# A decoder's second layer on two samples: sample 0's recurrence beside sample 1's attention, and a PE filler that waits for the first hidden maximum

## The chip, the cores and the metric

The kernel runs on all 8 cores of one Trainium2 chip; each core takes two of the sixteen samples ("sample 0" and "sample 1" of the core) and no core waits for another. The metric is the device time of the slowest core in microseconds (us). PE is the matrix engine (TensorE), DVE the vector engine, ACT the scalar engine, POOL GpSimd, SP the queue that issues DMAs.

## The reference

Two decoder layers with normalisation behind each step, on x of 16 x 128 tokens x 512 features. Only the second layer is touched:

```python
x = _layernorm(x + _L1_attn_ref(x, Wq, bq, Wk, bk, Wv, bv, Wo, bo))    # 16 heads of 32
x = _layernorm(x + _L1_xattn_ref(16, 128, 512, w, u, x, ctx_2048))     # a recurrence over tokens
x = _layernorm(x + _L1_ffn_ref(x, w1, w2))                             # 512 -> 2048 -> 512, quantised
# the recurrence, by token, k = x, v = ctx:
#   y = (A p + E v) / (A q + E);   p, q, o = A2 p + E2 v, A2 q + E2, max(w + o, k)
# the last step: both matmuls on rows quantised to 8 bits by the row's largest magnitude
```

## The kernel before

`second_layer` runs after the first layer and the weight quantisation, from about 312 us of the span on. For each engine there is a generator `sample(b)` with a step for each part of the layer, and `yield` gives each part a name. `take_turns` runs the two generators of an engine against each other in the order of the table `ORDER`, so this table alone decides how the steps of sample 0 and sample 1 alternate on PE, DVE, ACT and POOL. Within an engine all instructions run in that order; between engines they wait on semaphores.

The parts of a sample, in order, with the tiles that name them in rows: products `q` and `k` (PE, L1643; DVE adds the bias into `qT_before` and `kT_no`); `scores` (PE L1680, DVE mask L1962 and maximum L1965); `weights` (ACT, 16 exponentials of 128x128, L1796); `values` (PE L1634, DVE into `v`); `turned` (PE transposes the four weight tiles, drained by DVE for sample 0 and by ACT for sample 1); `weigh` and `spread` (PE L1702, L1709) and the product `oT_out` (DVE L1986); `output` (PE L1634, DVE `x`); `norm4`. Then the recurrence: `keys` (PE turns x, ACT copies `kk`), the running maximum `on` (a DVE scan, L2001), exponents on ACT, the scans `qn` and `pn` (L2017, L2021), `terms` (three DVE products L2025 to L2028, and PE sums each pair by turning, L1726), `quotient` (DVE reciprocal L2031 and the products behind it), `norm5` and the quantised row `xq` (L2048). Then the hidden layer: `turn5` (PE turns `xq`, ACT drains it to `xqT`), `up` (PE, four banks of 512, L1634 with `w1q`; DVE evicts at L2054, ACT applies the gelu at L1835), `big0` to `big3` (DVE maxima `hmax`, L2059, steps `hm0` to `hm3`), `round` and `bound` (ACT L1842, DVE L2075), `down` (PE, L1755) and the tail (DVE L2086 to L2097).

PSUM is eight banks, four for each sample. `keep_busy(n)` is n matmuls of 128 columns on a constant into sample 1's fourth bank; nobody reads them. In the kernel before, 16 of them stand on PE behind `up` of sample 0, and 4 behind `down` of sample 0.

Of the kernel before, what the change touches and what calls it, by code (L numbers as in the profile page):

```python
# [908 lines left out]
def thought(nc, dram, W, x2, last, xT, half, ident, identb, d1, d2, d1_in, d2_in, early, early_in, second_in, tw, attention):  # L909
# [6 lines left out]
    with ExitStack() as ctx:  # L916
# [360 lines left out]
        def _(dve):  # L1277
# [191 lines left out]

PARTS = ("row mix mixed mixed_norm norm3 products products2 products3 queries keys1 scores scores3 weights values summed turned inverse weigh spread output norm4 keys running exponents "
         "differences states states2 terms quotient norm5 turn5 up up1 up2 up3 big0 big1 big2 big3 biggest "
         "round round1 round2 round3 bound bound1 bound2 bound3 quantise down scaled norm6").split()
ORDER = [("row", 0), ("mix", 0), ("mixed", 0), ("mixed_norm", 0), ("row", 1), ("norm3", 0), ("products", 0), ("mix", 1)]
ORDER += [("products2", 0), ("mixed", 1), ("mixed_norm", 1), ("norm3", 1), ("products3", 0), ("queries", 0), ("keys1", 0)]
ORDER += [("products", 1), ("queries", 1), ("scores", 0), ("products2", 1), ("products3", 1), ("keys1", 1), ("scores3", 0)]
ORDER += [("scores", 1), ("scores3", 1), ("weights", 0), ("weights", 1), ("values", 0), ("summed", 0), ("turned", 0), ("values", 1)]
ORDER += [("summed", 1), ("inverse", 0), ("turned", 1), ("weigh", 0), ("inverse", 1), ("spread", 0), ("weigh", 1), ("spread", 1)]
ORDER += [("output", 0)]  # L1480
ORDER += [("norm4", 0), ("output", 1), ("keys", 0), ("running", 0), ("norm4", 1), ("exponents", 0), ("keys", 1), ("running", 1)]
ORDER += [("differences", 0), ("exponents", 1), ("states", 0), ("differences", 1), ("states2", 0), ("terms", 0), ("states", 1)]
ORDER += [("quotient", 0), ("states2", 1), ("terms", 1), ("norm5", 0), ("turn5", 0), ("quotient", 1)]
ORDER += [("up", 0), ("up1", 0), ("norm5", 1), ("turn5", 1), ("up2", 0), ("up3", 0)]
ORDER += [(part, 0) for part in PARTS[PARTS.index("big0"):PARTS.index("round2")]]
ORDER += [("up", 1), ("bound", 0), ("up1", 1), ("round2", 0), ("bound1", 0), ("up2", 1), ("big0", 1), ("bound2", 0), ("round3", 0)]
ORDER += [("up3", 1), ("big1", 1), ("bound3", 0), ("big2", 1), ("quantise", 0), ("big3", 1), ("biggest", 1), ("down", 0)]
ORDER += [(part, 1) for part in PARTS[PARTS.index("round"):PARTS.index("down")]]
ORDER += [("scaled", 0), ("norm6", 0), ("down", 1), ("scaled", 1), ("norm6", 1)]


# [13 lines left out]
def second_layer(nc, dram, W, x2_ob, mix, causal, ident, identb, second_in, attention, wqk_in, wvo_in, ctx_in):  # L1505
# [4 lines left out]
    with ExitStack() as ctx:  # L1510
# [6 lines left out]
        def sem(name):  # L1517
# [101 lines left out]
        def _(pe):  # L1619
# [33 lines left out]
            def sample(b):  # L1653
# [3 lines left out]
                def block_of(tile):  # L1657
                    return lambda c: tile[:, c * 128:(c + 1) * 128]
# [28 lines left out]
                for j in range(4):  # L1687
                    pe.wait_ge(scalar_did.sem, scalar_did.at(0, f"exp{j}"))
                    turn(bank[j], f"p{j}", of_hidden(p_h[b], j))
                yield "inverse"  # L1690
# [54 lines left out]
                for n in TILES[b]:  # L1745
                    pe.wait_ge(done.sem, done.at(0, f"hq{n}"))
# [3 lines left out]
                for tiles in (TILES[b][:3], TILES[b][3:]):  # L1750
                    for part, own, cols in (("ya", ka, slice(0, HALF)), ("yb", kb, slice(HALF, D))):
# [26 lines left out]
        def _(act):  # L1778
# [5 lines left out]
            def sample(b):  # L1784
# [14 lines left out]
                yield "turned"  # L1799
                if b:  # L1800
                    for j in range(4):
                        drain(bank[j], f"p{j}", of_hidden(pT_hq[b], j))
                yield "spread"
                drain(k1, "inv", heads[b][:])
# [13 lines left out]
                for c in range(NC):  # L1818
                    op = act.activation(kept[:, c, 1:T1], of_chunk(qT_before[b][:], c), ACT.Exp, bias=ww[:, c:c + 1])
                op.then_inc(*mine.did("a2"))  # L1820
                act.wait_ge(done.sem, done.at(0, "e2"))
                act.activation(current(new), chunks(heads[b][:]), ACT.Exp).then_inc(*mine.did("e2"))
                yield "differences"
# [34 lines left out]
        @block.gpsimd  # L1858
        def _(pool):
            pool.memset(magic[:], MAGIC)  # L1860
            pool.memset(power[:], -0.5)
            pool.tensor_copy(of_head[:], ident[0:H1, 0:H1].rearrange("p (h o) -> p h o", o=1).to_broadcast([H1, H1, D1]))\
                .then_inc(heads_table, 1)

            def tables():

                for b in range(B):
                    pool.memset(vv[b][:, :, 0:1], 0.0)
                    pool.memset(kk_[b][:, :, 0:1], NEVER)
                pool.memset(decay[:, :, 0:1], NEVER)  # L1870
                pool.tensor_copy(current(decay), per_feature(ww)).then_inc(set_up, 1)

            def sample(b):
                done, mine = vector[b], gpsimd[b]

                def deviation(n, eps):
                    reciprocal_deviation(pool, done.sem, done.at(0, "moments" + n.replace("f", "")), mine, 0, st[b][:, 7:8],
                                         rs[b][:], power[:], eps, tick, "eps" + n, "rstd" + n)

                yield "mix"  # L1880
                deviation("f", 1e-6)
                yield "mixed_norm"
                deviation("3", 1e-5)
                yield "weights"
# [12 lines left out]

        @block.vector
        def _(dve):
# [3 lines left out]
            def sample(b):  # L1903
# [53 lines left out]
                for j in range(4):  # L1957
# [8 lines left out]
                yield "values"  # L1966
                dve.wait_ge(k3.filled, k3.full(0, "v"))
                dve.tensor_tensor(v1[b][:, 0:D], k3.t[:], bv, ALU.add).then_inc(k3.drained, 1)
# [54 lines left out]
                dve.wait_ge(scalar_did.sem, scalar_did.at(0, "now"))  # L2023
                after("q")
                dve.tensor_tensor(chunks(kT_no[b][:]), chunks(a), previous(qn[b]), ALU.mult).then_inc(*mine.did("aq"))  # L2025
                dve.tensor_tensor(chunks(x3T_uk[b][:]), chunks(e), current(vv[b]), ALU.mult).then_inc(*mine.did("ev"))
# [4 lines left out]
                dve.reciprocal(heads[b][:], k2.t[:]).then_inc(k2.drained, 1)  # L2031
                dve.wait_ge(k1.filled, k1.full(0, "num"))
                dve.wait_ge(k2.drained, k2.read(0, "den"))
                dve.tensor_tensor(r, k1.t[:], heads[b][:], ALU.mult).then_inc(k1.drained, 1)
# [175 lines left out]
```

## Time and profile before

| what | value |
|---|---|
| runs, device time | 436.06, 455.44, 457.15 us, median 455.44 us |
| profiled execution, device time | 434.73 us |
| its span, slowest core (core 2) | 432.8 us |
| spans of the eight cores | 429.2 to 432.8 us |
| time around the span | 434.73 - 432.8 = 1.9 us |
| busy share over the span | PE 87%, DVE 59%, ACT 43%, POOL 23% |
| mean granted PE clock | 0.959 to 0.961 |

The span is the stretch from a core's first to its last instruction. The shares are means over the two layers, and say little of the last 118 us, where the change is.

### The profile page before, as it was taken

Reading aid. Unit: us, or ns where it says so; the run is one execution under the profiler, and the core shown is the slowest. Engines: PE = TensorE matmul, PEld = TensorE weight load, DVE = VectorE, ACT = ScalarE, POOL = GpSimd, SP = SyncE. Lnnn points to the kernel's source line nnn. Section 1 sums busy time; section 2 is a strip of 40 time slices with the busy share of each in tenths; the row PEclk is TensorE's granted clock in tenths of the full one; section 3 lists DMA queues with packets and bytes.
Section 4 is the critical chain, followed back from the end, with each engine's and each line's share of the span. In section 5 each row is a group of like instructions: output and inputs, shape, how many; then the busy total and the mean of one; then the engine's idle time right before and its main releaser. Section 6 shows DMA issues by size and latency. Waiting matters only on the chain. (4 is left out here: it accounts for less than half of the span.)

```text
span 432.8 us, 6940 instructions; the slowest of 8 cores (429.2 to 432.8 us)
## 1 busy us (share of the span) xinstructions
PE 376.1 (87%) x2538; PEld 241.4 (56%) x2540; DVE 254.0 (59%) x570; ACT 185.0 (43%) x503; POOL 97.6 (23%) x176
## 2 busy tenths in 40 slices
PE   5989999999699999999999899999889796358492
PEld 5668777766235444544444375666579562357271
DVE  0133533342448666657775147988464936899955
ACT  2322513133037664655666263554322931802640
POOL 1101111112104443242524024343330202010001
PEclk9899999999989999999999999999999999589967
DMA  7999100000079993000000026671760000000001
GB/s 182 274 240 351 39 0 2 0 0 2 0 226 307 256 357 145 1 2 0 2 1 2 1 92 241 212 233 64 160 271 2 2 2 0 0 1 2 0 2 48
DMA packets 9448, 40.23 MB, mean 93 GB/s; under 512 B 1972, under 2 KB 3144, under 8 KB 6856
## 3 DMA queue, kind: packets, MB, share of 16 engines
q1 hardware_dynamic: 8584, 39.63, 29.6%
q8 instruction: 21, 0.34, 0.3%
q10 hardware_dynamic: 832, 0.17, 0.3%
q14 instruction: 11, 0.09, 0.1%
HBM read 39.26 MB, written 0.53 MB: 92 GB/s over the span
## 5 line engine op out<-in xcount | busy, mean ns | idle before, releaser
L892 POOL TENSOR_SCALAR px<-px,xsum 128x512 f32<-128x512 f32 x64 | 43.1, 692 | 73.2 <-DVE xsum L794 72.9
L729 ACT ACTIVATE px<-xs,xmax 128x512 f32<-128x512 f32 x48 | 32.6, 687 | 26.0 <-DVE xmax L789 26.0
L789 DVE TENSOR_REDUCE xmax<-xs 128x1 f32<-128x512 f32 x48 | 30.1, 683 | 17.5 <-PE xs L638 17.5
L646 PEld LDWEIGHTS xt<-identf,px 128*128 128x128 f32 x256 | 28.8, 141 | 19.6 <-issue 16.6
L646 PE MATMUL xt<-identf,px 128*128 128x128 f32 x256 | 34.5, 276 | 2.6 <-ACT pT L723 2.5
L638 PE MATMUL xs<-kx,qx 64*128 64x512 f32 x96 | 32.2, 625 | 0.5 <-ACT qx L739 0.3
L404 ACT ACTIVATE pa<-pa,amax 128x128 f32<-128x128 f32 x32 | 12.4, 390 | 45.9 <-DVE amax L473 45.9
L661 PE MATMUL xo<-pT,vx 128*64 128x512 f32 x128 | 30.8, 604 | 0.9 <-DVE x L819 0.9
L307 PE MATMUL y<-wo,oaT 128*128 128x512 f32 x64 | 29.0, 596 | 0.8 <-DVE oaT L481 0.8
L500 POOL TENSOR_SCALAR pa<-pa,ainv 128x128 f32<-128x128 f32 x32 | 11.3, 372 | 74.9 <-DVE ainv L477 74.9
L799 DVE COPY pT<-xt 128x512 f32<-128x512 f32 x32 | 22.0, 686 | 6.4 <-PE xt L646 5.9
L723 ACT ACTIVATE pT<-xt 128x512 f32<-128x512 f32 x32 | 19.3, 602 | 9.4 <-PE xt L646 9.4
L96 POOL TENSOR_SCALAR rstd<-moments 128x1 f32<-128x1 f32 x10 | 4.0, 404 | 83.9 <-DVE moments L1914 54.1
L638 PEld LDWEIGHTS xs<-kx,qx 64*128 64x128 f32 x96 | 10.6, 185 | 20.4 <-issue 19.8
L481 DVE COPY oaT<-ot 128x512 f32<-128x512 f32 x8 | 5.5, 691 | 23.6 <-PE ot L295 23.6
L307 PEld LDWEIGHTS y<-wo,oaT 128*128 128x128 f32 x64 | 11.5, 190 | 12.6 <-issue 11.5
L661 PEld LDWEIGHTS xo<-pT,vx 128*64 128x64 f32 x128 | 8.1, 136 | 15.9 <-issue 15.6
L638 PE MATMUL gate_bank<-kx,qx 64*128 64x512 f32 x32 | 16.5, 596 | 0.0
L426 DVE COPY kT<-pr 128x512 f32<-128x512 f32 x8 | 5.5, 692 | 18.3 <-PE pr L252 18.3
L1643 PE MATMUL bank<-x3T_uk,d 128*128 128x128 f32 x128 | 15.0, 277 | 0.7 <-ACT x3T_uk L1782 0.7
L1184 PE MATMUL up<-d,tT 128*32 128x256 f32 x256 | 15.5, 382 | 0.0
L1643 PEld LDWEIGHTS bank<-x3T_uk,d 128*128 128x128 f32 x128 | 14.5, 192 | 1.0 <-ACT x3T_uk L1782 0.9
(356 smaller groups left out, 843.7 us busy)
## 6 DMA issues: line engine op xcount, KB each, us to landing
d<-dram_d_in SPq DMA_DIRECT2D x2, 4096.0 KB, 30.3
early_w_rows<-dram_w_in SPq DMA_DIRECT2D x4, 1024.0 KB, 24.2
w_rows<-dram_w_in SPq DMA_DIRECT2D x4, 1024.0 KB, 6.7
wo<-dram_wo_in SPq DMA_DIRECT2D x1, 3072.0 KB, 29.8
rows<-dram_rows_in SPq DMA_DIRECT2D x1, 1280.0 KB, 28.7
wo<-dram_wo_in SPq DMA_DIRECT2D x1, 1024.0 KB, 16.3
early_square<-dram_agg_in SPq DMA_DIRECT2D x1, 1024.0 KB, 6.6
gate<-dram_gate_in SPq DMA_DIRECT2D x1, 1024.0 KB, 21.4
```

What stands on the lines that cost most here:

```text
L307: mm = pe.matmul(y[b].t[:], oaT[:, b, h, :], wo[:, h, :], start=(h == 0), stop=(h == H0 - 1))
L404: ex = act.activation(tile, tile, ACT.Exp, bias=amax[:, u % 2, j:j + 1], accum_out=asum[:, u % 2, j:j + 1])
L638: pe.matmul(bank.t[:], q[own(e), u % 2, i * 128:(i + 1) * 128], k[own(e), u % 2, :], start=True, stop=True)\
L646: mm = pe.transpose(xt[e].t[:, m * 128:(m + 1) * 128], px[:, t % 4, e, m * 128:(m + 1) * 128], ident[:])
L661: mm = pe.matmul(xo.t[own(e), :], v[:, b, m, n:n + DX], pT[:, u % 2, e, m, :], start=(m == 0), stop=(m == 3))
L723: act.activation(pT[:, u % 2, 0, :, i * 128:(i + 1) * 128], xt[0].t[:].rearrange("p (m q) -> p m q", m=4), ACT.Copy)\
L729: act.activation(px[:, t % 4, e, :], bank.t[:], ACT.Exp, bias=xmax[:, t % 4, e:e + 1], accum_out=xsum[:, t % 4, e:e + 1]).then_inc(bank.dr ...
L789: dve.tensor_reduce(xmax[:, t % 4, e:e + 1], bank.t[:], X, ALU.max, negate=True).then_inc(x_max[e], 1)
L799: dve.tensor_copy(pT[:, u % 2, 1, :, i * 128:(i + 1) * 128], xt[1].t[:].rearrange("p (m q) -> p m q", m=4))\
L892: pool.tensor_scalar(tile, tile, xinv[:, t % 4, e:e + 1], 1.0, ALU.mult, ALU.mult).then_inc(x_norm[e], 1)
L1184: mm = pe.matmul(up[i][n * PAD:(n + 1) * PAD, 0:HALF], tT[:, c, :], d1[:, c, n * D + i * HALF:n * D + (i + 1) * HALF], start=(c == 0), sto ...
L1643: mm = pe.matmul(bank.t[:, m * 128:(m + 1) * 128], w[:, c, m * 128:(m + 1) * 128], xT[:, c * 128:(c + 1) * 128], start=(c == 0), stop=(c = ...
```

## The change

The table `ORDER` is written anew, and six parts are cut in two so that it can place their halves: `values`/`valued` (the matmul and the DVE addition), `turned`/`turned2` on PE and ACT, `exponents`/`exponents2` and `changes` on ACT, `terms`/`terms2`, `sums` on PE, and `quotient`/`quotient2`. POOL's addition for sample 1 becomes the part `biased`, and POOL's tables of the recurrence are made with sample 0. Sample 0's values go to the third bank of sample 1, which is free then. The fillers move: 10 instead of 16, ahead of the turn of sample 1's `xq`, behind a wait for sample 0's first hidden maximum (`hm0`); the 4 behind `down` go. No arithmetic changes.

```diff
-ORDER += [("scores", 1), ("scores3", 1), ("weights", 0), ("weights", 1), ("values", 0), ("summed", 0), ("turned", 0), ("values", 1)]
+ORDER += [("scores", 0), ("scores3", 0), ("weights", 0), ("values", 0), ("valued", 0), ("products", 1), ("queries", 1)]
...
-                     "vT s2 p2 attended den xq h2 t2" if b else "vT s2 p2 it0 attended den xq h2 t2",
-                     "x3T s3 v p3 h3 t3 ya" if b else "x3T s3 v p3 it1 h3 t3"))] for b in range(B)]
+                     "vT v0 s2 p2 attended den xq h2 t2" if b else "vT s2 p2 it0 attended den xq h2 t2",
+                     "x3T s3 v1 p3 h3 t3 ya" if b else "x3T s3 p3 it1 h3 t3"))] for b in range(B)]
...
-                by_token(k3, "v", block_of(x3T_uk[b]), lambda c: wv[:, c, :])
+                by_token((banks[1][2], k3)[b], f"v{b}", block_of(x3T_uk[b]), lambda c: wv[:, c, :])
...
                 yield "turn5"
+                if b:
+                    pe.wait_ge(k3.drained, k3.empty(0, "h3"))
+                    pe.wait_ge(vector[0].sem, vector[0].at(0, "hm0"))
+                    keep_busy(10)
                 pe.wait_ge(done.sem, done.at(0, "bound"))
                 turn(k2, "xq", xq[b][:])
...
-                if b == 0:
-                    free = banks[1][3]
-                    pe.wait_ge(free.drained, free.empty(0, "h3"))
-                    keep_busy(16)
...
-                if b == 0:
-                    free = banks[1][3]
-                    pe.wait_ge(free.drained, free.read(0, "h3"))
-                    keep_busy(4)
...
-                if b == B - 1:
+                if b == 0:
                     tables()
```

On DVE, in the recurrence, the kernel before alternates the two samples. In its rows `on_1` is the running maximum of sample 1, and `qn_0` and `pn_0` are the scans of sample 0:

```order
L2001 SCALAR_TENSOR_TENSOR on_1<-decay,kk_1 128x516
L2003 MEMSET p_h_1 128x4 x2
L2011 TENSOR_TENSOR kT_no_0<-x3T_uk_0,on_0 128x512
L2007 TENSOR_TENSOR qT_before_1<-on_1 128x512
L2008 TENSOR_TENSOR heads_1<-kk_1,on_1 128x512
L2017 SCALAR_TENSOR_TENSOR qn_0<-p_h_0 128x516
L2011 TENSOR_TENSOR kT_no_1<-x3T_uk_1,on_1 128x512
L2019 TENSOR_TENSOR v1_0<-p_h_0,vv_0 128x516
L2021 SCALAR_TENSOR_TENSOR pn_0<-p_h_0,v1_0 128x516
```

The same engine in the changed kernel, from the product `oT_out_1` of sample 1's attention to `on_1`:

```order
L1986 TENSOR_TENSOR oT_out_1<-bank0_1,heads_1 128x512
L2017 SCALAR_TENSOR_TENSOR qn_0<-p_h_0 128x516
L2019 TENSOR_TENSOR v1_0<-p_h_0,vv_0 128x516
L2021 SCALAR_TENSOR_TENSOR pn_0<-p_h_0,v1_0 128x516
L1990 TENSOR_TENSOR x1<-bank2_1,x1 128x512
L1911 BN_STATS moments1_1<-x1 128x6
L1913 BN_AGGR moments1_1<-moments1_1 128x2
L2025 TENSOR_TENSOR kT_no_0<-p_h_0,qn_0 128x512
L1995 TENSOR_SCALAR x1<-x1,moments1_1,rstd1_1 128x512
L2027 TENSOR_TENSOR x3T_uk_0<-p_h_0,vv_0 128x512
L2029 TENSOR_TENSOR qT_before_0<-p_h_0,pn_0 128x512
L2001 SCALAR_TENSOR_TENSOR on_1<-decay,kk_1 128x516
```

All of sample 0's scans and terms now stand ahead of `on_1`, between the attention steps of sample 1. On PE, at the start of the hidden layer, the kernel before has:

```order
L1634 MATMUL bank3_0<-w1q,xqT_0 128x512 x4
L1651 MATMUL bank3_1<-identf 128x128 x16
L1626 MATMUL bank2_1<-identb,xq_1 128x128 x4
L1634 MATMUL bank0_1<-w1q,xqT_1 128x512 x4
```

and the changed kernel:

```order
L1631 MATMUL bank3_0<-w1q,xqT_0 128x512 x4
L1648 MATMUL bank3_1<-identf 128x128 x10
L1623 MATMUL bank2_1<-identb,xq_1 128x128 x4
L1631 MATMUL bank0_1<-w1q,xqT_1 128x512 x4
```

The filler stands at the same place in the row of instructions and is shorter; what differs besides is its wait, which the order doesn't show. On ACT, in both kernels, the drain of sample 1's `xq` stands ahead of sample 0's third and fourth gelu; in the changed kernel:

```order
L1778 ACTIVATE xqT_0<-bank2_0 128x512
L1834 ACT_TABLE_LOAD
L1834 ACTIVATE p_h_0<-p_h_0 128x512 x2
L1778 ACTIVATE xqT_1<-bank2_1 128x512
L1834 ACTIVATE p_h_0<-p_h_0 128x512 x2
```

These five rows keep their places; only the line numbers moved.

## Rows read from the trace of the kernel before

**Rows 1.** Cores: span and mean granted clock of PE.
```profile
core 2: 432.8 us, clock 0.959
core 3: 429.2 us, clock 0.961
```

**Rows 2.** Window of core 2: stretch, length, busy time by engine, clock, DMA.
```profile
370.00:378.00 8.00, 3.04 (x12) 2.78 (x13) 7.96 (x13) 6.69 (x14) 0.00 (x0) 0.50 0.00 0
```

**Rows 3.** Timeline, attention of sample 1: start, us, instruction, idle time before it.
```profile
339.08 0.69 DVE L1962 SCALAR_TENSOR_TENSOR p_h<-bank,causal 128x512 f32<-128x512 f32 x1 [0.21 <-PE bank L1680]
356.24 0.69 DVE L1986 TENSOR_TENSOR oT_out<-bank,heads 128x512 f32<-128x512 f32 x1 [1.40 <-ACT heads L1782]
369.70 1.23 DVE L2001 TENSOR_TENSOR_SCAN on<-decay,kk 128x516 f32<-128x516 f32 x1 [1.80 <-ACT kk L1809]
```

**Rows 4.** Timeline, what the attention costs PE (a fp32 product has two records).
```profile
326.26 5.52 PE L1643 MATMUL bank<-x3T_uk,d 128*128 128x128 f32 x48
328.25 0.69 DVE L1955 TENSOR_TENSOR kT_no<-bank,columns 128x512 f32<-128x512 f32 x1 [2.06 <-PE bank L1643]
331.71 1.17 PE L1680 MATMUL bank<-kT_no,qT_before 32*128 32x128 f32 x32
339.02 3.70 PE L1634 MATMUL bank<-d,x3T_uk 128*128 128x512 f32 x8
```

**Rows 5.** Groups on ACT, 334 to 356 us: instruction, count | busy, mean ns | idle before.
```profile
L1796 ACT ACTIVATE p_h<-p_h,pmax 128x128 f32<-128x128 f32 x32 | 12.3, 387 | 6.0 <-DVE pmax L1965 6.0
...
L1782 ACT ACTIVATE pT_hq<-bank 128x512 f32<-128x512 f32 x4 | 2.1, 603 | 3.0 <-PE bank L1626 3.0
```

**Rows 6.** Timeline, DVE in the recurrence behind on_1, and POOL beside a scan.
```profile
364.27 1.23 DVE L2001 TENSOR_TENSOR_SCAN on<-decay,kk 128x516 f32<-128x516 f32 x1
364.55 0.94 POOL L96 TENSOR_SCALAR rstd<-moments 128x1 f32<-128x1 f32 x1 [2.61 <-DVE moments L1914]
...
370.88 0.68 DVE L2011 TENSOR_TENSOR kT_no<-x3T_uk,on 128x512 f32<-128x512 f32 x1
372.68 1.22 DVE L2017 TENSOR_TENSOR_SCAN qn<-p_h 128x516 f32<-128x516 f32 x1
376.28 0.67 DVE L2025 TENSOR_TENSOR kT_no<-p_h,qn 128x512 f32<-128x512 f32 x1
```

**Rows 7.** Timeline, PE behind pauses, and its filler (16 matmuls, 32 records).
```profile
373.98 2.04 PE L1726 MATMUL bank<-identf,p_h 128*128 128x128 f32 x8 [6.15 <-ACT p_h L1829]
387.60 2.08 PE L1726 MATMUL bank<-identf,kT_no 128*128 128x128 f32 x8 [5.10 <-DVE kT_no L2025]
396.41 3.73 PE L1651 MATMUL bank<-identf 128*128 128x128 f32 x32
```

**Rows 8.** Timeline, from sample 1's xq to sample 0's four hidden maxima.
```profile
401.09 0.43 DVE L2048 TENSOR_SCALAR xq<-heads 128x512 bf16<-128x512 f32 x1
401.44 1.40 DVE L2054 SCALAR_TENSOR_TENSOR p_h<-bank,quant_scales,s 128x512 f32<-128x512 f32 x2
402.01 0.60 ACT L1782 ACTIVATE xqT<-bank 128x512 bf16<-128x512 bf16 x1 [2.62 <-PE bank L1626]
402.51 1.14 ACT L1835 ACTIVATE p_h<-p_h 128x512 f32<-128x512 f32 x2
402.76 2.46 DVE L2059 TENSOR_REDUCE hmax<-p_h 128x1 f32<-128x512 f32 x4
```

**Rows 9.** Timeline, the end: down of sample 0, the last quantised tile, the tail.
```profile
412.47 6.39 PE L1755 MATMUL bank<-w2q,pT_hq 128*128 128x256 bf16 x32
416.31 0.43 DVE L2075 TENSOR_SCALAR pT_hq<-p_h 128x512 bf16<-128x512 f32 x1 [0.28 <-ACT p_h L1842]
420.67 3.72 PE L1755 MATMUL bank<-w2q,pT_hq 128*128 128x256 bf16 x32
421.13 0.47 DVE L2086 SCALAR_TENSOR_TENSOR oT_out<-bank,quant_scales,s 128x256 f32<-128x256 f32 x1
429.81 0.55 DVE L2097 TENSOR_SCALAR oT_out<-oT_out,moments,rstd 128x512 f32<-128x512 f32 x1 [1.05 <-POOL rstd L98]
```

More of the change, by code:

```diff
@@ L1468 @@
 H1, D1 = 16, 32
-PARTS = ("row mix mixed mixed_norm norm3 products products2 products3 queries keys1 scores scores3 weights values summed turned inverse weigh spread output norm4 keys running exponents "
-         "differences states states2 terms quotient norm5 turn5 up up1 up2 up3 big0 big1 big2 big3 biggest "
-         "round round1 round2 round3 bound bound1 bound2 bound3 quantise down scaled norm6").split()
 ORDER = [("row", 0), ("mix", 0), ("mixed", 0), ("mixed_norm", 0), ("row", 1), ("norm3", 0), ("products", 0), ("mix", 1)]
-ORDER += [("products2", 0), ("mixed", 1), ("mixed_norm", 1), ("norm3", 1), ("products3", 0), ("queries", 0), ("keys1", 0)]
@@ L1477 @@
-ORDER += [("products", 1), ("queries", 1), ("scores", 0), ("products2", 1), ("products3", 1), ("keys1", 1), ("scores3", 0)]
-ORDER += [("scores", 1), ("scores3", 1), ("weights", 0), ("weights", 1), ("values", 0), ("summed", 0), ("turned", 0), ("values", 1)]
-ORDER += [("summed", 1), ("inverse", 0), ("turned", 1), ("weigh", 0), ("inverse", 1), ("spread", 0), ("weigh", 1), ("spread", 1)]
-ORDER += [("output", 0)]
-ORDER += [("norm4", 0), ("output", 1), ("keys", 0), ("running", 0), ("norm4", 1), ("exponents", 0), ("keys", 1), ("running", 1)]
@@ L1482 @@
[L1482 to L1486, printed above, removed]
@@ L1487 @@
-ORDER += [("up3", 1), ("big1", 1), ("bound3", 0), ("big2", 1), ("quantise", 0), ("big3", 1), ("biggest", 1), ("down", 0)]
-ORDER += [(part, 1) for part in PARTS[PARTS.index("round"):PARTS.index("down")]]
+ORDER += [("products2", 0), ("mixed", 1), ("mixed_norm", 1), ("products3", 0), ("norm3", 1), ("queries", 0), ("keys1", 0)]
+ORDER += [("scores", 0), ("scores3", 0), ("weights", 0), ("values", 0), ("valued", 0), ("products", 1), ("queries", 1)]
+ORDER += [("summed", 0), ("turned", 0), ("turned2", 0), ("products2", 1), ("inverse", 0), ("products3", 1), ("keys1", 1)]
@@ new lines @@
+ORDER += [("weigh", 0), ("spread", 0), ("scores", 1), ("scores3", 1), ("weights", 1), ("output", 0), ("values", 1), ("valued", 1)]
+ORDER += [("biased", 1), ("norm4", 0), ("summed", 1), ("turned", 1), ("keys", 0), ("turned2", 1), ("running", 0), ("exponents", 0)]
+ORDER += [("inverse", 1), ("differences", 0), ("weigh", 1), ("spread", 1), ("exponents2", 0), ("changes", 0), ("states", 0), ("states2", 0)]
+ORDER += [("output", 1), ("terms", 0), ("norm4", 1), ("terms2", 0), ("keys", 1), ("sums", 0), ("running", 1), ("exponents", 1), ("exponents2", 1)]
@@ new lines @@
+ORDER += [("differences", 1), ("changes", 1), ("quotient", 0), ("states", 1), ("states2", 1), ("quotient2", 0), ("terms", 1), ("terms2", 1), ("sums", 1)]
+ORDER += [("norm5", 0), ("turn5", 0), ("quotient", 1), ("up", 0), ("quotient2", 1), ("up1", 0), ("norm5", 1), ("turn5", 1)]
+ORDER += [("up2", 0), ("up3", 0), ("big0", 0), ("big1", 0), ("big2", 0), ("big3", 0), ("biggest", 0), ("round", 0), ("round1", 0)]
+ORDER += [("up", 1), ("bound", 0), ("round2", 0), ("up1", 1), ("bound1", 0), ("round3", 0), ("up2", 1), ("bound2", 0), ("up3", 1)]
@@ L1489 @@
+ORDER += [("bound3", 0), ("big0", 1), ("big1", 1), ("big2", 1), ("quantise", 0), ("big3", 1), ("biggest", 1), ("down", 0)]
+ORDER += [("round", 1), ("round1", 1), ("round2", 1), ("bound", 1), ("bound1", 1), ("bound2", 1), ("bound3", 1), ("quantise", 1)]
 ORDER += [("scaled", 0), ("norm6", 0), ("down", 1), ("scaled", 1), ("norm6", 1)]
@@ L1684, in sample @@
                 pe.wait_ge(wvo_in, 3 * 16)
-                by_token(k3, "v", block_of(x3T_uk[b]), lambda c: wv[:, c, :])
+                by_token((banks[1][2], k3)[b], f"v{b}", block_of(x3T_uk[b]), lambda c: wv[:, c, :])
                 yield "turned"
                 for j in range(4):
+                    if j == 2:
+                        yield "turned2"
                     pe.wait_ge(scalar_did.sem, scalar_did.at(0, f"exp{j}"))
@@ L1731, in sample @@
                                        (done.sem, done.at(0, "aq"), kT_no[b])))
+                yield "sums"
                 turned_sum(k1, "num", ((done.sem, done.at(0, "ev"), x3T_uk[b]), (done.sem, done.at(0, "ap"), qT_before[b])))
                 yield "turn5"
+                if b:
+                    pe.wait_ge(k3.drained, k3.empty(0, "h3"))
+                    pe.wait_ge(vector[0].sem, vector[0].at(0, "hm0"))
+                    keep_busy(10)
                 pe.wait_ge(done.sem, done.at(0, "bound"))
@@ L1801, in sample @@
                     for j in range(4):
+                        if j == 2:
+                            yield "turned2"
                         drain(bank[j], f"p{j}", of_hidden(pT_hq[b], j))
@@ L1820, in sample @@
                 op.then_inc(*mine.did("a2"))
+                yield "exponents2"
                 act.wait_ge(done.sem, done.at(0, "e2"))
                 act.activation(current(new), chunks(heads[b][:]), ACT.Exp).then_inc(*mine.did("e2"))
-                yield "differences"
+                yield "changes"
                 past, now = past_and_now(b)
@@ L1883, in sample @@
                 deviation("3", 1e-5)
-                yield "weights"
+                yield "biased" if b else "weights"
                 pool.wait_ge(done.sem, done.at(0, "max3"))
                 pool.tensor_tensor(base[b][:], res[b][:], bo, ALU.add).then_inc(*mine.did("x3b"))
-                if b == B - 1:
+                if b == 0:
                     tables()
@@ L1965, in sample @@
                     dve.tensor_reduce(pmax[b][:, 4 * j:4 * j + 4], tile, X, ALU.max, negate=True).then_inc(*mine.did(f"max{j}"))
-                yield "values"
-                dve.wait_ge(k3.filled, k3.full(0, "v"))
-                dve.tensor_tensor(v1[b][:, 0:D], k3.t[:], bv, ALU.add).then_inc(k3.drained, 1)
+                yield "valued"
+                own = (banks[1][2], k3)[b]
+                dve.wait_ge(own.filled, own.full(0, f"v{b}"))
+                dve.tensor_tensor(v1[b][:, 0:D], own.t[:], bv, ALU.add).then_inc(own.drained, 1)
                 yield "summed"
@@ L2031, in sample @@
                 dve.reciprocal(heads[b][:], k2.t[:]).then_inc(k2.drained, 1)
+                yield "quotient2"
                 dve.wait_ge(k1.filled, k1.full(0, "num"))
```

1 line of the change is left out of this document (added).

## The prediction

> **What bounds the kernel now.** I read the cores first: the slowest spans 432.8 us at a mean clock of 0.959, the fastest 429.2 at 0.961 [rows 1], so all do the same work and differ in how long PE runs at its lower level. The change begins at 312 us; nothing ahead of it moves. Then I read the stretches. Through sample 1's attention PE and DVE wait for each other in turn; from 370 us on the recurrence is DVE's alone: 7.96 of 8.00 us busy, with PE at half clock [rows 2]. So two things set the end: DVE's queue between the running maximum `on_1` at 369.70 [rows 3] and sample 1's `xq`, which ends at 401.52 (401.09 + 0.43, [rows 8]), and behind it the hidden layer, where one wait hands over to the next. The new order must shorten the first and must not lengthen the second.
>
> **The attention, part by part.** All times of the changed kernel below are estimates, set out on the clock of the profiled core 2.
> The bias of sample 0's keys is added at 328.25 in both orders, until 328.94, but `scores` of sample 0 start only at 331.71, behind products of sample 1 [rows 4]. Now they start at once, 3 us earlier. Behind them PE has to do, before `scores` of sample 1: these scores 1.2, sample 0's values 3.6 (3.70 for eight records), `q` and `k` of sample 1, 32 records each at 5.52 / 48 = 0.115, 7.4 together, sixteen turns of one record 1.9, `weigh` as sixteen small products like the scores 1.2, `spread` as eight records 0.9: 16.2 us [rows 4]. So `scores` of sample 1 start at 329.0 + 16.2 = 345.2, and its first mask at 346.3 instead of 339.08 [rows 3], 7.2 us later. In return its attention meets no more of sample 0's on PE. From mask to `oT_out_1` took 17.2 us (339.08 to 356.24). Now: first mask and maximum 1.4, sixteen exponentials at 12.3 / 32 = 0.38, 6.2, four drains 2.1 [rows 5]; on ACT between them sample 0's `kk` 0.6, its biased copy and its first exponents, which are cut in four and so dearer, 1.2 each; the spread's drain 0.6, and 1.9 for the waits between engines: 15.2, so `oT_out_1` starts at 361.5. Behind it product 0.7, `output` 3.6, addition and moments 1.7, deviation 1.1, norm 0.6, turn 0.7, copy 0.6: 9.0, where before it took 13.5, since sample 0's `output` and recurrence stood between. `on_1` starts at 370.5 plus 0.4 (below), 370.9: **1.2 later** than before. Bounds: 0.5 and 3, as the 1.9 for waits may be 1 or 4.
>
> A step of POOL belongs here. POOL's first operation of a deviation took 0.94 us beside a DVE scan, and ended with it (365.49 and 365.50) [rows 6]. In the new order `kT_no_0` (0.67) stands on DVE right behind sample 1's moments, so that operation can end with it, some 0.4 later than if it started on its own. The Trainium skill, page "SBUF — State Buffer", says that DVE and GpSimd share a port pair which whoever starts first holds for the whole instruction, also a DVE operation with two SBUF inputs against a GpSimd read. By that rule, the trace agrees; without it the 0.4 falls away, and the sum is 0.4 lower.
>
> **The recurrence.** Between `on_1` and `xq_1` before lie 31.8 us, hardly any of it idle. What leaves this stretch is sample 0's: the difference 0.6 at 370.88, scan and product 1.2 + 0.6 at 372.68, scan 1.2, and the three terms at 0.6 from 376.28 [rows 6]: 5.4 us of DVE. They now run in DVE's waits during sample 1's attention, at no cost. What becomes late next are short waits, as fewer steps of the other sample cover them: for the deviation of sample 1's fifth norm (about 1 us, of which one eviction covers 0.6), for the first bank of `up` (0.4), and for the turned sums at half clock (0 to 2). I take 1.7. `xq_1` ends at 401.5 + 1.2 - 5.4 + 1.7 = 399.0, **2.5 earlier**; bounds 0.5 and 4.5.
>
> **The filler's new place.** This is the step I trust most. Before, `xq_1` is turned and drained at once (402.01 + 0.60), while DVE evicts two banks of sample 0 and takes its maxima; the four maxima end at 402.76 + 2.46 = 405.22, 3.7 us behind `xq_1` [rows 8]. Now PE waits for `hm0` first. On DVE `hm0` stands behind `xq_1` and two evictions, and so comes 2.0 us behind `xq_1` (two at 0.62, a maximum at 0.69, [rows 8]). Then the ten fillers, then the turn 0.4 to 0.5 (402.01 - 401.52), then the drain 0.6. And on ACT the third and fourth gelu of sample 0 stand behind this drain: 0.6 each, then the last maximum 0.7, with the handovers 3.1 behind the filler. Who waits is thus sample 0: `hm2` and `hm3`, its scale, its rounding and its `down`.
> The ten fillers are 20 records. Before, 32 took 3.73, 0.117 each [rows 7]: 2.3 us. But that filler followed `up` directly. The new one follows a pause of PE of about 8 us: `up` of sample 0 ends at 391 to 393.5, `hm0` comes at 401. Behind pauses of 6.15 and 5.10 us eight records took 2.04 and 2.08, 0.25 each, the level of 1.2 GHz [rows 7]. All 20 at it: 4.7. I take 4.2, as the clock may come back before their end. With this the last maximum is at 399.0 + 2.0 + 4.2 + 3.1 = 408.3, **3.1 later** than 405.22: the 2.5 gained are spent, and 3.1 more.
> The Trainium skill, page "TensorE: Matmul & The Clock Gate", section "What's actually happening", lets the full clock come only behind sustained work. By that rule, the trace agrees: the filler is what buys the clock back, at half speed, in front of the one turn that everybody waits for.
>
> **The end.** Before, `down` of sample 0 starts 7.25 behind the last maximum and takes 6.39, since PE is at half clock there, where sample 1's takes 3.72 at the full one; then come 4 fillers, 8 records, 0.9, and sample 1's last turns, though its last quantised tile was there at 416.31 + 0.43 = 416.74 [rows 9]. This slack can absorb the delay. Now `down` starts at 408.3 + 7.25 = 415.6. At the full clock it ends at 419.4, before sample 1's last tile at 408.3 + 11.5 = 419.8; the turn, the copy and the tail from 421.13 on (9.2 us to 430.36, [rows 9]) then end at about 429.9, 0.5 earlier than before. At half clock it ends at 422.0, and turns and tail take 10.8 as before (the turns begin 1.1 ahead of the products at 420.67, the tail ends at 430.36): 432.8, **2.4 later**. Which of the two depends on PE's pause before `down`. It was 6 us with four short turns in it, and is as long or 3 us shorter now; the eight cores will differ, as they do now [rows 1], and the slowest counts. So I take 2.4. In this case the 0.9 of the 4 fillers would come off; I leave it against a start of `down` that much later.
>
> **The sum.** 434.73 (432.8 + 1.9 around the span) + 2.4 = **437.1 us**, 0.55% more. This is on the level of the profiled execution and of the run of 436.06. The median of the runs shown is 455.44, 4.8% above the profiled one, with the same work; a median of the changed kernel may fall on that level too, at 437.1 x 455.44 / 434.73 = 458.
>
> **Rivals.**
> 1. The filler costs little and `down` runs at full clock on all cores. For it: `up` of sample 1 now ends closer to `down`. Against: the pauses in [rows 7]. The last maximum is at 406.4 with a filler of 2.3; the last tile 417.9, end 428.0: -2.4, 432.3 us; with the upper bound of the middle's gain, 430.5.
> 2. Slower on one mechanism: PE stays at 1.2 GHz from the filler through `up` of sample 1 and `down`. Filler 4.7 (+0.5), `up` 6.8 instead of 3.4, of which some 2 reach its evictions, `down` 6.4, and a middle that gains 0.5 instead of 2.5 (+2): +6.9, 441.6 us. It decides from the point where the pause before the filler is followed by less work than brings the clock back; the drop behind 5 to 6 us speaks for it, the return within the sums at 380 us against it.
> 3. The 9 us by which sample 0's scans come earlier carry through, because its quotient and `xq_0` are early and the hidden layer of sample 0 hides everything behind. Against: DVE's order puts `on_1` and sample 1's differences ahead of that quotient. It would give 425 us.
> 4. The new order does what it says but stalls on ACT, where sample 0's exponents stand between sample 1's drains: each of three handovers 3 us: 446 us.
>
> **How the numbers follow.** The forecast, 433.5 to 440 by the bounds of the filler and the middle: 0.60. Rival 1: 0.20. Rival 2: 0.12, a third of it beyond 2% (8.7 us, about what a measurement of this kernel can tell from no change). Rival 3: 0.04. Rival 4: 0.04. Faster by over 2%: 0.04; within: 0.88; slower: 0.08. The range must take in rival 1, 431, and the other level of the runs, 459; on the level of the profiled execution alone it is 431 to 442.
>
> **What would show it.** Right: DVE idle 4 to 6 us in a row among the four maxima of sample 0, ended by ACT's gelu; a filler of over 3 us; `xq_1` 1 to 4 us earlier and the last maximum 2 to 5 later; sample 0's `qn` and `pn` near 363. Wrong: `hm0` early enough for the filler to hide, or `xq_1` later than before.

## The result and the profile after

The changed kernel takes **1.0064 times** the time of before, interval 1.0035 to 1.0093: 0.6% slower, some 2.8 us. The profiled execution took 439.55 us (before: 434.73), with 437.7 us on the slowest core. The medians, 449.97 us of 14 runs for the changed kernel and 455.12 us of 14 for the one before, each mix executions of 436 to 441 us with others of 453 us and more, in which some cores have a granted clock of 0.90 or less, so they are not set against each other, and the ratio compares like with like only.

The cores of the changed kernel, to be read against [rows 1]:

```profile
core 2: 431.0 us, clock 0.951
core 3: 437.7 us, clock 0.945
```

Before, the slowest and the fastest core lay 3.6 us apart at nearly the same clock. Now they lie 6.7 apart, and the granted clock is lower on both. I work with points of the layer, counted from its first DVE instruction (312.7 us in the trace of before, 312.8 in that of after), as the five cores show them that have no dip of the clock early in the layer (before, cores 0, 1, 2, 4 and 7; after, cores 0, 2, 4, 5 and 7; the first mask of the others is 1.6 or more later in both).

| point | before | after | moved | forecast |
|---|---|---|---|---|
| first mask of sample 1 | 26.4 | 33.4 | +7.0 | +7.2 |
| `oT_out_1` starts | 43.5 | 49.2 | +5.7 | +5.3 |
| `on_1` starts | 57.0 | 60.4 | +3.4 | +1.2 |
| `xq_1` ends | 88.8 | 87.2 | -1.6 | -2.5 |
| last hidden maximum of sample 0 | 92.5 | 96.8 | +4.3 | +3.1 |
| `down` of sample 0 starts | 99.8 | 103.2 | +3.4 | +3.1 |
| last step of the layer | 117.3 to 117.9 | 119.6 to 120.1 | +2.4 | +2.4 |

The last row is that of eight cores before and of four after. After, core 2 ends at 118.2, cores 1, 3 and 6 at 122.4 to 122.9. The places behind the table, as the timeline of core 3 shows them (start, us, instruction, idle time before it in brackets), answer to [rows 3] and [rows 6]:

```profile
347.83 0.68 DVE L1961 SCALAR_TENSOR_TENSOR p_h<-bank,causal 128x512 f32<-128x512 f32 x1
...
361.72 1.58 PE L1708 MATMUL bank<-pinvT,of_head 16*128 16x128 f32 x8 [0.59 <-DVE pinvT L1982]
...
364.04 0.69 DVE L1986 TENSOR_TENSOR oT_out<-bank,heads 128x512 f32<-128x512 f32 x1 [1.77 <-ACT heads L1778]
364.65 1.22 DVE L2017 TENSOR_TENSOR_SCAN qn<-p_h 128x516 f32<-128x516 f32 x1
364.78 5.84 PE L1631 MATMUL bank<-d,oT_out 128*128 128x512 f32 x8 [1.48 <-DVE oT_out L1986]
366.49 1.23 DVE L2021 TENSOR_TENSOR_SCAN pn<-p_h,v 128x516 f32<-128x516 f32 x1
370.66 0.69 DVE L1990 TENSOR_TENSOR x<-bank,x 128x512 f32<-128x512 f32 x1 [2.93 <-PE bank L1631]
372.32 0.69 DVE L2025 TENSOR_TENSOR kT_no<-p_h,qn 128x512 f32<-128x512 f32 x1
372.60 0.47 POOL L96 TENSOR_SCALAR rstd<-moments 128x1 f32<-128x1 f32 x1 [15.49 <-DVE moments L1913]
375.66 1.23 DVE L2001 TENSOR_TENSOR_SCAN on<-decay,kk 128x516 f32<-128x516 f32 x1 [0.17 <-ACT kk L1807]
```

Sample 0's scans `qn` and `pn` stand where the forecast had them, in the wait of sample 1's attention. What it had not is the 5.84 us of sample 1's `output`: eight records that took 3.70 for the values before [rows 4]. The windows of this core (stretch, length, busy time by engine with counts, granted clock of PE) show the level:

```profile
355.00:361.00 6.00, 4.75 (x56) 3.35 (x55) 3.38 (x8) 4.26 (x14) 1.99 (x3) 1.00 0.01 3
361.00:371.00 10.00, 7.93 (x28) 4.25 (x22) 5.26 (x8) 4.46 (x9) 0.00 (x0) 0.66 0.00 0
404.00:409.00 5.00, 4.47 (x21) 4.43 (x22) 0.98 (x2) 0.00 (x0) 0.00 (x0) 0.50 0.02 3
410.00:414.00 4.00, 3.63 (x16) 1.49 (x16) 2.89 (x9) 2.34 (x5) 0.00 (x0) 0.99 0.00 0
418.00:425.00 7.00, 6.56 (x41) 4.93 (x42) 4.49 (x13) 4.12 (x8) 0.00 (x0) 0.59 0.00 0
```

PE is at full clock until 361, and at 0.66 on average over the next ten microseconds, so at half clock for most of that time and not for all of it; around the fall it waited 0.88 us for a drain and 0.59 for the turned inverse, and `output` followed a third wait of 1.48. All eight cores have these three waits. Before, sample 0's `output` and sample 1's stood there as one block without a pause, sixteen records in 7.13 us, at a clock of 1.00 (core 2, timeline and window):

```profile
355.44 7.13 PE L1634 MATMUL bank<-d,oT_out 128*128 128x512 f32 x16
355.00:363.00 8.00, 7.99 (x25) 3.69 (x23) 3.19 (x6) 0.60 (x1) 0.74 (x2) 1.00 0.00 0
```

The hidden layer on the same core, answering to [rows 8]:

```profile
402.05 0.43 DVE L2050 TENSOR_SCALAR xq<-heads 128x512 bf16<-128x512 f32 x1
402.39 1.40 DVE L2056 SCALAR_TENSOR_TENSOR p_h<-bank,quant_scales,s 128x512 f32<-128x512 f32 x2
403.71 1.27 DVE L2061 TENSOR_REDUCE hmax<-p_h 128x1 f32<-128x512 f32 x2
404.53 4.61 PE L1648 MATMUL bank<-identf 128*128 128x128 f32 x20 [6.65 <-DVE hmax L2061]
408.93 0.63 PE L1623 MATMUL bank<-identb,xq 128*128 128x128 bf16 x4
409.61 0.60 ACT L1778 ACTIVATE xqT<-bank 128x512 bf16<-128x512 bf16 x1 [9.77 <-PE bank L1623]
410.26 3.63 PE L1631 MATMUL bank<-w1q,xqT 128*128 128x512 bf16 x16 [0.69 <-ACT xqT L1778]
410.75 1.28 DVE L2061 TENSOR_REDUCE hmax<-p_h 128x1 f32<-128x512 f32 x2 [5.77 <-ACT p_h L1834]
418.44 6.23 PE L1755 MATMUL bank<-w2q,pT_hq 128*128 128x256 bf16 x32 [0.45 <-ACT pT_hq L1778]
```

Follow it from the top. `xq_1` ends at 402.48. PE waits 6.65 us for `hm0`, runs the filler 4.61 us at a clock of 0.50, turns, ACT drains, and only then does ACT give the third gelu. DVE stands idle 5.77 us for it, and the last maximum ends at 412.03, 9.6 behind `xq_1` where it was 3.7 [rows 8]. `up` runs at the full clock (0.99) and takes 3.63 us, as it did before, and `down` of sample 0 is in the main at half of it: 6.23 us, where core 2 before had 6.39.

Core 2 of the same execution shows the other case, and is the fastest core:

```profile
399.81 4.61 PE L1648 MATMUL bank<-identf 128*128 128x128 f32 x20 [6.65 <-DVE hmax L2061]
...
405.53 5.33 PE L1631 MATMUL bank<-w1q,xqT 128*128 128x512 bf16 x16 [0.69 <-ACT xqT L1778]
...
413.71 3.75 PE L1755 MATMUL bank<-w2q,pT_hq 128*128 128x256 bf16 x32 [0.66 <-ACT pT_hq L1778]
```

Here the same filler did not bring the full clock for the whole of `up` (5.33 instead of 3.63), and it is `down` that got it (3.75 instead of 6.23). The end of this core came 1.4 us or more ahead of the others.

### The profile page after: what moved, and what is told of

The parts are those of the page before. It is cut to its first block and busy times, and to the rows that moved or that the text cites. A ratio compares the mean times of both kernels' runs of the same rounds, so it can differ in the third digit from the quotient of the medians.

```text
span 437.7 us, 6903 instructions; the slowest of 8 cores (431.0 to 437.7 us)
## 1 busy us (share of the span) xinstructions
PE 380.9 (87%) x2520; PEld 244.0 (56%) x2520; DVE 253.4 (58%) x570; ACT 185.2 (42%) x503; POOL 96.5 (22%) x176
## 5 line engine op out<-in xcount | busy, mean ns | idle before, releaser
L1640 PE MATMUL bank<-x3T_uk,d 128*128 128x128 f32 x128 | 16.6, 294 | 0.7 <-ACT x3T_uk L1778 0.7
L1640 PEld LDWEIGHTS bank<-x3T_uk,d 128*128 128x128 f32 x128 | 16.3, 209 | 1.4 <-ACT x3T_uk L1778 0.9
L1206 PE MATMUL part<-d,hT 128*32 128x256 f32 x256 | 15.3, 381 | 0.4 <-issue 0.4
```

The source lines that it names most:

```text
L1206: mm = pe.matmul(part[i][n * PAD:(n + 1) * PAD, 0:HALF], hT[:, j, n, :], d2[:, 4 * n + j, of_half(i)], start=(j == 0), stop=(j == 3), skip ...
L1640: mm = pe.matmul(bank.t[:, m * 128:(m + 1) * 128], w[:, c, m * 128:(m + 1) * 128], xT[:, c * 128:(c + 1) * 128], start=(c == 0), stop=(c = ...
```

## The experiments

The theory: the new order of the engines' work gains something, and the filler behind its new wait loses more. The rivals: the order itself costs (by the half clock in its `output`), or the fillers only move the clock about and cost nothing. "The order" below is everything in the change but the fillers and the wait ahead of sample 1's turn.

**The order with the old fillers.** From the changed kernel:

```diff
 # PE, turn5
-                if b:
-                    pe.wait_ge(k3.drained, k3.empty(0, "h3"))
-                    pe.wait_ge(vector[0].sem, vector[0].at(0, "hm0"))
-                    keep_busy(10)
 # PE, behind up
+                if b == 0:
+                    free = banks[1][3]
+                    pe.wait_ge(free.drained, free.empty(0, "h3"))
+                    keep_busy(16)
 # PE, behind down: the same with free.read(0, "h3") and keep_busy(4)
```

> The changed kernel with its new order and banks, but with the fillers of the kernel before: 16 behind sample 0's up, 4 behind its down, and no wait for hm0. Theory (the new filler loses what the new order gains): sample 1's xq is turned at once, the last maximum of sample 0 comes 3.7 us behind xq_1 instead of 9.6, PE runs in down at either clock; the time falls by 4 to 6 us against the changed kernel and stands 2 to 4 us below the kernel before, ratio to before 0.990 to 0.996. Rival (the loss is in the attention, where PE falls to half clock in sample 1's output, and the new filler hides): within 1.5 us of the changed kernel, ratio 1.003 to 1.010.

Measured: ratio **0.9944**, interval 0.9911 to 0.9977 (median 435.52 against 438.28). The filler and the turn on core 2:

```profile
399.79 3.73 PE L1648 MATMUL bank<-identf 128*128 128x128 f32 x32
...
404.61 0.40 PE L1623 MATMUL bank<-identb,xq 128*128 128x128 bf16 x4 [1.08 <-DVE xq L2054]
```

32 records directly behind `up` take 3.73 us and end ahead of the turn, which waits for `xq` alone; the last maximum is 3.7 behind `xq_1` again. So the order alone gains, and the change loses by its filler and the wait ahead of it.

**The order with no fillers.** As above, without the lines added.

> The changed kernel without the ten fillers and without the wait for hm0, and with no filler anywhere in the hidden layer. Theory: what the fillers buy in clock is less than what they cost, so it is no slower than the new order with the old fillers; ratio to before 0.984 to 0.992. Rival (the fillers pay: without them PE stays at 1.2 GHz through up and down of both samples, 3.4 + 2.5 us): 3 us slower than with the old fillers, ratio 0.997 to 1.003.

Measured: ratio **0.9904**, interval 0.9885 to 0.9923 (433.60 against 438.28). Core 1:

```profile
403.90 0.43 DVE L2046 TENSOR_SCALAR xq<-heads 128x512 bf16<-128x512 f32 x1
...
405.56 2.45 DVE L2057 TENSOR_REDUCE hmax<-p_h 128x1 f32<-128x512 f32 x4
405.68 5.27 PE L1631 MATMUL bank<-w1q,xqT 128*128 128x512 bf16 x16 [0.69 <-ACT xqT L1774]
...
414.43 3.75 PE L1751 MATMUL bank<-w2q,pT_hq 128*128 128x256 bf16 x32 [0.66 <-ACT pT_hq L1774]
```

The four maxima are one group without a break, and end 3.7 behind `xq_1`. `up` runs in part at half clock (0.66 granted from 405 to 411), no eviction waits for it, and `down` behind it has the full clock on six of eight cores. So wait and fillers of the change cost 1.6%: 1.0064 against 0.9904. Against the old fillers the intervals still touch (0.9944 and 0.9904); there the layers tell more. On cores whose first mask is at 33.4 it ends at 114.1 to 114.9 with the old fillers; without them it ends at 112.3 and 114.1 here, and at 112.4 to 114.1 in the second run below.

**The wait without the fillers.** From the changed kernel, only `keep_busy(10)` goes.

> The changed kernel with PE's wait for hm0 ahead of sample 1's turn kept, and its ten fillers taken out. It splits the 5.9 us by which the last maximum moves behind xq_1. Theory (sum of rows): the wait alone costs 2.0 us less what DVE does meanwhile, so the last maximum comes about 5 us behind xq_1, the ten fillers 4.6 more; ratio to before 0.988 to 0.994. Rival (the wait is the cost, the fillers only fill it): within 1.5 us of the changed kernel, ratio 1.003 to 1.008.

Measured: ratio **0.9936**, interval 0.9912 to 0.9960. Core 0:

```profile
403.30 0.43 DVE L2049 TENSOR_SCALAR xq<-heads 128x512 bf16<-128x512 f32 x1
...
405.74 0.58 PE L1623 MATMUL bank<-identb,xq 128*128 128x128 bf16 x4 [6.61 <-DVE hmax L2060]
...
407.50 1.28 DVE L2060 TENSOR_REDUCE hmax<-p_h 128x1 f32<-128x512 f32 x2 [1.28 <-ACT p_h L1833]
```

The turn waits for `hm0`, and the last maximum ends at 408.78, 5.1 behind `xq_1`. So of the 5.9 us that the change adds there, the wait makes 1.4 and the ten fillers 4.5. In the whole time they weigh about 0.3% and 1.3%; the 0.3% (0.9936 against 0.9904) is not clear of the intervals, the 1.3% is.

**The old order with the new filler.** The kernel before, without its 16 and 4 fillers, with the four lines ahead of sample 1's turn.

> The kernel before, with its order, and only the fillers moved as in the change: none behind up and down of sample 0, ten ahead of the turn of sample 1's xq behind the wait for hm0. Theory: the last maximum of sample 0 comes 5.9 us later, of which some 2 disappear in the slack ahead of sample 1's last turns; 3.5 to 5 us slower than before, ratio 1.008 to 1.012. Rival (the new filler is harmless in itself and costs only in the new order): ratio 0.997 to 1.003.

Measured: ratio **1.0101**, interval 1.0063 to 1.0140. Core 0:

```profile
405.59 0.43 DVE L2044 TENSOR_SCALAR xq<-heads 128x512 bf16<-128x512 f32 x1
...
408.08 4.14 PE L1651 MATMUL bank<-identf 128*128 128x128 f32 x20 [5.75 <-DVE hmax L2055]
...
413.62 1.28 DVE L2055 TENSOR_REDUCE hmax<-p_h 128x1 f32<-128x512 f32 x2 [5.10 <-ACT p_h L1831]
```

The same picture in the old order: `xq_1` ends at 406.02 and the last maximum at 414.90, 8.9 behind it (8.6 to 9.5 on the eight cores). The loss belongs to the wait and filler, not to their meeting with the order.

**The old order with no fillers**, three times (the kernel before, both fillers removed).

> The kernel before, with its order, and no filler in the hidden layer (neither the 16 nor the 4, and no wait for hm0). With the run of the new order without fillers (0.9904) it makes the pair that shows what the order alone is worth. Theory (the order is a gain of its own, some 1.5 us at xq_1 and more behind it): this one gains 1 to 2.5 us on the kernel before, ratio 0.994 to 0.998, and the new order stands 2 to 4 us below it. Rival (all of the 4 us of that run came from the fillers, the order gives nothing): ratio 0.989 to 0.992, like the new order without fillers.

Measured: medians 456.9 and 458.54. The ratio that comes with it, 1.05 (1.0365 to 1.0635), sets executions of 455 to 460 us against two of 434.52 and 436.38, so it says nothing of the edit. On the cores of that run at a clock of 0.95 or more the layer ends at 114.1 to 117.0, where the kernel before has 117.3 to 117.9, and `down` takes 3.7 on all of them but one (5.1). On core 7, whose first mask is at 26.4, `on_1` and `xq_1` stand at 57.0 and 88.8 as before, and the layer ends at 114.1:

```profile
409.93 3.66 PE L1751 MATMUL bank<-w2q,pT_hq 128*128 128x256 bf16 x32
```

The kernel before ends at 117.3 to 117.6 on such cores. Most of these 3.5 us are `down` of sample 0, 3.66 instead of 6.05 to 6.39. So in the old order too the fillers cost more than they buy.

> The old order without fillers in the hidden layer once more, since its ratio had too few runs to be read. On the undisturbed cores of that profile the last step ended 114.1 us behind the layer's start where the kernel before has 117.3 to 117.9. Theory: ratio to before 0.992 to 0.997, 2 to 4 us above the new order without fillers. Rival (the order gives nothing): equal to the new order without fillers, 0.989 to 0.992.

Measured: 457.56 against 460.56, no ratio; the medians' quotient is 0.9935.

> The old order without hidden-layer fillers a third time, for a ratio from executions that can be compared. The middle runs of its second call stood at 457.56 against 460.56 for the kernel before and 455.54 for the new order without fillers. Theory: ratio 0.992 to 0.996. Rival (the order gives nothing): 0.989 to 0.991.

Measured: 452.63 against 455.50, no ratio; quotient 0.9937. The two quotients agree to 0.0002 but have no interval, and the one execution of each kernel without a slowed core reads 436.17 against 437.37, a quotient of 0.9973. I take the old fillers' cost as some 0.6% of the time, an estimate. Firmer is the layer. In the three profiles the cores with a mean clock of 0.90 or less start it later (331 to 337 us into the span instead of 309 to 314), but take no longer for it. Of the eleven cores whose first mask is at 26.4 ten end at 114.1, the other at 115.5, where the kernel before has 117.3 to 117.6. Beside the new order without fillers, 112.3 to 114.1 on cores that start as well (first mask 33.4), this leaves the order itself 0 to 1.8 us there, and by the quotients 0.3% to 0.5%.

**The half clock in `output`.** The order with no fillers, and small ones in the waits of PE in sample 1's attention:

```diff
 # PE, at sample 1's steps
                 yield "spread"
+                if b:
+                    keep_busy(3)
...
                 yield "output"
+                if b:
+                    keep_busy(6)
```

> The new order without fillers in the hidden layer, with 3 fillers ahead of sample 1's spread and 6 ahead of its output, in PE's waits there (0.6 and 1.5 us in the trace of the changed kernel). Theory (on_1 came 2.2 us later than forecast because PE lost the clock in these waits and output took 5.84 us instead of 3.7): output of sample 1 takes 3.7 us on most cores, on_1 comes 1 to 2 us earlier against the mask; in the time at most 1.5 us, ratio 0.985 to 0.991. Rival (the clock falls for what lies earlier in the attention, or the fillers themselves delay output): output still 5 to 6 us, on_1 the same or up to 1 us later, ratio 0.990 to 0.994.

Measured: median 453.21 against 458.54, no ratio. The one execution with all cores at 0.951 or more took 426.91 us, beside 434.52 and 436.38 for the kernel before. In the profiled one six cores were at a clock of 0.961 or more, and span 423.4 to 425.4. The timeline of core 0:

```profile
358.17 0.94 PE L1648 MATMUL bank<-identf 128*128 128x128 f32 x6
360.12 1.60 PE L1648 MATMUL bank<-identf 128*128 128x128 f32 x12
361.67 3.70 PE L1631 MATMUL bank<-d,oT_out 128*128 128x512 f32 x8
...
370.40 1.23 DVE L2001 TENSOR_TENSOR_SCAN on<-decay,kk 128x516 f32<-128x516 f32 x1 [0.17 <-ACT kk L1807]
```

`output` takes 3.70 us, on all eight cores here and in both runs that repeat this; in the changed kernel it took 5.34 to 5.84, and in no run with the new order and without these nine less than 5.13. On the five of the six cores whose first mask is at 33.4 `on_1` comes at 58.9 to 59.3 instead of 60.4, `xq_1` ends at 85.8 to 86.1 instead of 87.2, and the layer at 110.7 to 111.1 instead of 112.3 to 114.1 without these nine. The sixth has its mask at 35.0 and ends at 112.0. These fillers take 2.5 us and lie in waits: `oT_out_1` comes 0.2 later than without them, which the shorter `output` more than gives back. That is the difference to the ten of the change.

> The new order without hidden-layer fillers and with 3 and 6 fillers in PE's waits ahead of sample 1's spread and output, once more for its time. On the undisturbed cores of its profile on_1 came 1.1 to 1.5 us earlier than in the changed kernel and the last step ended at 111 us. Theory: ratio 0.984 to 0.988, the fastest of all. Rival (the gain at on_1 is given back, since the slowest core counts): 0.989 to 0.991.

Measured: ratio **0.9877**, interval 0.9831 to 0.9923 (454.95 against 460.56).

> The new order with warm output a third time, on the same chip as the old order without fillers. Theory: ratio 0.984 to 0.989, 2 to 4 us below the old order without fillers. Rival: the same as that kernel.

Measured: 449.42 against 455.50, no ratio; quotient 0.9867. The two executions with all cores at 0.947 or more took 428.19 and 429.55, beside 437.37 for the one such of the kernel before. With the 426.91 above these three stand 1.8% to 2.2% below the kernel before, without an interval. This is the version that beats both kernels.

> The new order without fillers in the hidden layer, beside the two others on the same chip. Ratio to before 0.988 to 0.992 as in its first run; between the old order without fillers and the one with warm output.

Measured, on the chip of the second warm run: ratio **0.9890**, interval 0.9858 to 0.9922 (455.54), which repeats the 0.9904. The nine small fillers' own share, 0.9877 against 0.9890, is inside the intervals, so the ratios do not show it. The cores do: those at a clock of 0.945 or more span 424.9 us on average with the nine (4 cores) and 426.3 without (6 cores) on this chip. On the chip of the first warm run they span 424.2 (28 cores), beside 426.9 (26 cores) for the next experiment, which has no fillers either.

**Sample 0's terms in the attention too.** The order with no fillers; DVE's part "terms" of sample 0 is renamed and stands ahead of sample 1's `output`:

```diff
-ORDER += [("inverse", 1), ("differences", 0), ("weigh", 1), ("spread", 1), ("exponents2", 0), ("changes", 0), ("states", 0), ("states2", 0)]
+ORDER += [("inverse", 1), ("differences", 0), ("weigh", 1), ("spread", 1), ("exponents2", 0), ("changes", 0), ("states", 0), ("states2", 0), ("products_of_terms", 0)]
```

> The new order without fillers in the hidden layer, and DVE's three products of sample 0's terms drawn ahead into its wait of 2.9 us for sample 1's output. Theory: DVE is the bound from on_1 on, and what leaves that stretch counts: the three products stand ahead of on_1 already, so on_1 moves only by the POOL step that no longer meets them, 0 to 0.6 us; ratio to before 0.986 to 0.991. Rival (PE's order has the sums of these terms behind output, and the turned x behind the sums, so that the new place delays it by 1 to 2 us): ratio 0.992 to 0.996.

Measured: median 454.79 against 458.54, no ratio. On the cores at a clock of 0.95 or more the layer ends at 112.1 to 114.5, the place it has without this edit; where the first mask is at 33.4 `on_1` is 0.3 earlier (60.1). POOL's step no longer starts beside `kT_no_0` there, and takes 0.19 us instead of 0.47 (core 0):

```profile
368.90 0.19 POOL L96 TENSOR_SCALAR rstd<-moments 128x1 f32<-128x1 f32 x1 [14.62 <-DVE moments L1909]
```

The 0.28 that it is shorter is the 0.3 by which `on_1` comes earlier. The prediction gave that step 0.4. DVE's products moved too, so this bears the step out and does not settle every tenth.

## Why the prediction came out as it did

**The number.** The predicted time was 437.1 us and the working under it said 0.55% more; measured is 0.64% more. Yet as a number the 437.1 is wrong. The step that failed is "The sum", where it says "This is on the level of the profiled execution and of the run of 436.06". The time before was given as a median, 455.44, and set against that 437.1 reads as a gain of 4%, where a loss was meant and a loss was measured; nothing in the profile supported such a gain. The same section had worked out 458 for the other level, which is where the time that goes with 455.44 belongs: five executions of the changed kernel on that level took 459.13 to 462.25. That the loss comes from the filler and its wait was right. That the size came out too is in part luck: on four cores `on_1` was 2.2 us later than forecast, the recurrence 1.3 shorter, the filler's stretch 0.3 longer and the slack 1.2 larger, and these cancel to the 2.4 us that were forecast.

**The attention.** The mask came 7.0 later for 7.2, `oT_out_1` 5.7 for 5.3. From there to `on_1` the working had 9.4 us; it took 11.2. This is the term that was mis-sized: `output` was put down at 3.6 us, as a row of before at the full clock, and ran in part at half clock, in 5.34 to 5.84 on the cores. So `on_1` came 3.4 later, outside the bounds of 0.5 and 3. There was a hint of it: the pauses that the estimate itself put at 1.9 us "for the waits between engines" are PE's too, and in [rows 7] PE ran at the lower level behind pauses, though those were of 5 and 6 us. That the level is the cause, and that the pauses make it, was shown by filling two of them, the 0.6 and the 1.5: 3.70 us on 24 of 24 cores.

**The POOL step** took 0.47 us, at 372.60, and ended with `kT_no_0` (373.07 and 373.01), as the forecast had it. On its own it takes 0.19, so it cost 0.3 where 0.4 was put down.

**The recurrence.** From `on_1` to `xq_1` lay 31.8 us, the forecast left 28.1, and 26.8 were measured. If the 5.4 us of sample 0's steps left the stretch in full, the short waits that were to cost 1.7 cost 0.4. With the 3.4 at its head `xq_1` is 1.6 earlier, for 2.5: two errors, of 2.2 and 1.3, nearly in balance.

**The filler.** Forecast: 2.0 to `hm0`, 4.2 for the filler, 3.1 behind it, together 9.3. Measured on core 3: 2.1, 4.6, 2.9, together 9.6. All eight cores had 4.6. DVE's idle time, ended by the gelu, was 5.77, for 4 to 6. The argument that carried it, that 20 records behind a pause of 6 us or more are at half clock and so cost twice what 32 records behind `up` suggest, was right to 0.4 us, though the pause was 6.65 us for the 8 put down. The wait alone costs 1.4 and the ten fillers 4.5. What they bought was `up` at 3.63 us on seven cores, instead of 5.0 to 5.3 without them, and nothing had waited for `up`.

**The end.** Of the 4.3 us at the last maximum 2.4 reach the end on four cores. The slack was 1.9 and not the 0.7 of the forecast: the stretch from that maximum to `down` took 6.4 instead of 7.3, as it does in every run with the new order, and the 0.9 of the four fillers that are gone, which I had set against a later start, came off in full. Three cores lose 2.5 to 3.0 more. They ran at half clock some 8.5 us into the layer. Before the change such a dip, 1.6 us at the mask, had left 0.3 at the end, as `down` of sample 0 took 4.9 to 5.0 us on those cores and 6.05 to 6.39 on the others; now it takes 6.2 there too, and nothing is given back. The forecast said the cores would differ and gave no price. That this is why the ratio came out at 0.64% rather than 0.55 is argued from the points of the cores and not tested.

**The rivals.** Rival 1 asked for a filler of 2.3 us: no core had it. Its other half, `down` at the full clock, came on core 2 alone, in a way that it had not described: behind an `up` at half clock. Rival 2 asked for half clock from filler to `down`, which no core shows from end to end. Rival 3, that sample 0's scans carry through: they stand 10.2 us earlier in the layer, and `xq_1` only 1.6. Rival 4: ACT did not stall the handovers by 3 us each, as the stretch from mask to `oT_out_1` took 15.8 us for the 15.2 forecast. (With the upper bound of the middle's gain rival 1's own terms give 430.3, not 430.5.)

## What to carry to other kernels

Cost a filler for the clock by where it stands: directly behind work it ran at 0.117 us a record and held up nothing queued behind it; behind a pause and in front of a turn that another sample's chain waits for, it cost 4.5 of its 4.6 us. Then look at the stages behind it: even the filler that held up nothing was a loss, as `down` later took 6.05 us or more with it and 3.66 without. Look for the pauses that a new order gives PE, and not only those that it takes from DVE: with those of 0.6 and 1.5 us filled, the next product took 3.70 us instead of 5.4. And say a forecast on the level on which the metric is given: the ratio first, then that ratio times the time that it is to be set against.

## What the runs showed of the hardware that I had not expected

- Here, work that is not urgent was better left at the lower level. With no filler `up` of sample 1 ran in part at 1.2 GHz (5.27 us instead of 3.63), kept PE occupied for longer, and `down` behind it had 2.4 GHz (3.75 instead of 6.23). With the filler `up` was fast on core 3, PE paused for longer, and `down` was slow. Every version with no filler ahead of `up` shows `down` at 3.7 to 3.8 on most cores. That the longer `up` is what kept the level is argued from these pairs; no run changes it alone.
- Around waits of 0.9, 0.6 and 1.5 us between short products PE fell to half clock, and the next product took 5.34 to 5.84 us; 18 small records in the last two of them kept the clock at 1.00 and the product at 3.70.
- The level differs between cores that run the same instructions at the same time: `up` 3.63 on core 3 and 5.33 on core 2, behind the same filler of 4.61 us. What decides it was not found.
